# A two-layer graph kernel on one core: biases loaded as single rows and columns, one-row products for group 0's gate biases, weights ahead of group 1's x, and the last half stored from another queue

**Trace summary.** How to read it: one execution, slowest core, us unless ns; L and a number is a source line. 1 busy time by engine, 2 the same in 40 slices (tenths; PEclk the granted TensorE clock), 3 DMA queues, 4 the chain that set the end, 5 groups by cost and what they waited for, 6 DMA issues and landing times.

```text
span 145.4 us, 3735 instructions
## 1 busy us (share of the span) xinstructions
PE 134.4 (92%) x1045; PEld 120.6 (83%) x1045; DVE 122.2 (84%) x527; ACT 104.8 (72%) x286; POOL 113.0 (78%) x212
## 2 busy tenths in 40 slices
PE   7699969999999999999999999999999998999830
PEld 2379958989898989989898989898989896989620
DVE  0999988979998989899989999998789697898760
ACT  0556764475695987699789689885698958799910
POOL 8688799995969796999999896989698936763330
PEclk9999999999999999999999999999999999999997
DMA  3798270204220527040555500422002050023143
GB/s 88 214 297 216 77 198 21 72 2 144 77 74 0 144 78 215 0 128 24 144 146 149 147 0 0 137 82 77 0 5 71 3 147 5 0 72 108 51 119 94
DMA packets 26136, 13.17 MB, mean 91 GB/s; under 512 B 889, under 2 KB 26114, under 8 KB 26114
## 3 DMA queue, kind: packets, MB, share of 16 engines
q1 hardware_dynamic: 25830, 12.78, 30.7%
q10 hardware_dynamic: 284, 0.13, 0.3%
HBM read 8.72 MB, written 4.19 MB: 89 GB/s over the span
## 4 chain that ended last, share of the span: by engine, by line
PE 79%; POOL 5%; DVE 5%; issue 3%; DMA 2%; ACT 1%; POOLq 0%; DVEq 0%
PE b_agg L1191 9%; PE b_e L1222 9%; PE b_hg L1209 9%; PE b_turn L1113 9%; PE b_v L1200 9%; PE b_pv L1231 8%; PE b_hg L1168 8%; PE b_hg L1181 8%; PE b_v L1113 5%; DMA pool_of_tiles<-in_x 2%; PE b_hg L1178 2%; POOL pool_of_tiles L400 2%; POOL pool_of_tiles L416 1%; DVE bn L745 1%; PE b_hg L1154 1%
## 5 line engine op out<-in xcount | busy, mean ns | idle before, releaser
L745 DVE BATCH_NORM_STATS2 bn<-pool_of_tiles 128x6 f32<-128x128 f32 x128 | 27.6, 277 | 3.0 <-DMA pool_of_tiles<-in_x 2.6
L409 POOL TENSOR_SCALAR pool_of_tiles<-pool_of_tiles,neg_means,roots 128x128 f32<-128x128 f32 x60 | 28.1, 480 | 1.3
L400 POOL TENSOR_SCALAR pool_of_tiles<-pool_of_tiles,neg_means,roots 128x128 f32<-128x128 f32 x60 | 27.0, 463 | 0.5
L416 POOL TENSOR_TENSOR pool_of_tiles<-att,pool_of_tiles 128x512 f32<-128x512 f32 x15 | 19.0, 1273 | 6.6 <-ACT att L509 6.6
L379 POOL TENSOR_TENSOR roots<-variances,minus_half 128x8 f32<-128x8 f32 x13 | 21.3, 1641 | 0.0
L545 ACT ACTIVATE p<-logits,neg_max 128x128 f32<-128x128 f32 x64 | 20.5, 399 | 0.6 <-DVE neg_max L843 0.6
L1191 PEld LDWEIGHTS b_agg<-vals,onehot 128*128 128x128 f32 x128 | 15.9, 191 | 4.0 <-issue 3.8
L1231 PE MATMUL b_pv<-hW,pT 128*128 128x129 f32 x128 | 17.1, 276 | 1.0 <-ACT att L509 0.7
L509 ACT ACTIVATE att<-b_pv,rinv 128x128 f32<-128x128 f32 x60 | 17.1, 373 | 1.0 <-DVE rinv L865 1.0
L1191 PE MATMUL b_agg<-vals,onehot 128*128 128x128 f32 x128 | 17.1, 277 | 0.6 <-issue 0.6
L1209 PE MATMUL b_hg<-w_hw,pool_of_tiles 128*128 128x130 f32 x128 | 17.2, 276 | 0.0
(11 more groups left out here) (148 smaller groups left out, 273.8 us busy)
## 6 DMA issues: line engine op xcount, KB each, us to landing
adj<-in_adj SPq DMA_DIRECT2D x16, 256.0 KB, 2.9
pool_of_tiles<-in_x SPq DMA_DIRECT2D x15, 256.0 KB, 2.8
out<-pool_of_tiles SPq DMA_DIRECT2D x15, 256.0 KB, 2.3
out<-pool_of_tiles SPq DMA_DIRECT2D x2, 128.0 KB, 2.8
pool_of_tiles<-in_x ACTq DMA_DIRECT2D x1, 128.0 KB, 2.9
pool_of_tiles<-in_x SPq DMA_DIRECT2D x1, 128.0 KB, 2.6
W_loop<-in_L_gnn_W_loop SPq DMA_DIRECT2D x1, 64.0 KB, 2.1
Wg_loop<-in_L_gnn_Wg_loop SPq DMA_DIRECT2D x1, 64.0 KB, 2.0
```

The costliest lines, as they stand in the source:

```text
L400: ins = pool.tensor_scalar(graph(xn0[r], b), graph(x[g % X_RING], b), neg_means[m][:, 0, b:b + 1], rstd[0][m][:, b:b + 1], ALU.add, ALU.mult)
L409: ins = pool.tensor_scalar(graph(xn1[r], b), graph(x1[g % Y_RING], b), neg_means[r][:, 1, b:b + 1], rstd[1][r][:, b:b + 1], ALU.add, ALU.mult)
L745: ins = nc.vector.bn_stats(bn[k][r][:, b, :], graph(tile, b))
```

**Starting point.**

| | before |
|---|---|
| median of 3 runs | 147.43 us (147.39 to 147.52) |
| profiled execution | 147.22 us, span 145.4 us |
| TensorE busy | 134.4 us (92%), mean granted clock 0.995 |
| VectorE busy | 122.2 us (84%) |
| ScalarE busy | 104.8 us (72%) |
| GpSimd busy | 113.0 us (78%) |
| chain that ended last | TensorE 79%, GpSimd 5%, VectorE 5%, issue 3%, DMA 2%, ScalarE 1% |

**Task.**

```
h = relu(layernorm(x))
t = h @ W_loop.T
vals = (t + b_loop) * sigmoid(t @ Wg_loop.T + bg_loop)
x = x + relu(adj.T @ vals)                 # per graph
h = relu(layernorm(x))
h = h @ W_w.T + W_b;  q = h @ Q_w.T + Q_b;  k = h @ K_w.T + K_b
e = leaky_relu(q @ k.T / sqrt(128), 0.2);  e = -1e9 where adj == 0
x = x + relu(softmax(e) @ h)
```

**Modification.** The three bias rows `b_loop`, `bg_loop` and `W_b` come on one partition each, and `ones` spreads them over all rows in one product; `W_b`, `Q_b` and `K_b` also come as columns. Group 0's gates begin with one-row products of these rows, and the bf16 parts (of the gate bias alone) serve the later groups. GpSimd no longer negates the means, but subtracts them. W_w is loaded ahead of x of group 1, Q_w and K_w from ScalarE's queue; the score weights are turned ahead of group 0's x in place of two filling products. ScalarE's queue stores the last half of group 15. The orders of all four programs, and of loads and stores, are changed in many places by a step or a few; two examples stand at the end.

```diff
+        def load_rows(engine):
+            for k, name in enumerate(("L0_gnn_b_loop", "L0_gnn_bg_loop", "L1_gnn_W_b")):
+                engine.dma_start(bias_row[:, k * D:(k + 1) * D], row).then_inc(rows_in, 16)
+        def load_columns(engine):
+            engine.dma_start(W_wb[:, D:D + 1], t["L1_gnn_W_b"].unsqueeze(1)).then_inc(column_in, 16)
...
         def sync_program(sp, S):
             load_first_half(sp, S, 1)
-            load_gate_row(sp, 1)
             load_gate_weights(sp)
+            load_value_weights(sp)
             load_x(sp, S, 1)
-            load_score_weights(sp)
+            load_columns(sp)
             load_adj(sp, S, 0)
...
             store_last(sp, S, 0)
-            store_last(sp, S, 1)
...
         def both_deviations(pool, S, g):
-            pool.tensor_scalar(neg_means[r][:, :, :], moments[r][:, :, :, 0], -1.0, 0.0, ALU.mult, ALU.add)
...
+        def fold_rows(act):
+            act.wait_ge(rows_spread, 1)
+            nc.scalar.activation(rows[:, 0:D], b_pv[:, 4 * D:5 * D], ACT.Copy, scale=0.5)
+            nc.scalar.activation(rows[:, D:3 * D], b_pv[:, 5 * D:7 * D], ACT.Copy).then_inc(rows_moved, 1)
...
+        def bias_first_gates(pe, half):
+            pe.wait_ge(rows_in, 48)
+            nc.tensor.matmul(hg_view[:, two, 0:D], halves[:, :], bias_row[:, 0:D].unsqueeze(1).to_broadcast([1, 2, D]),
+                             start=True, stop=False)
+            nc.tensor.matmul(hg_view[:, two, D:2 * D], ones[:, :], bias_row[:, D:2 * D].unsqueeze(1).to_broadcast([1, 2, D]),
+                             start=False, stop=False)
+        def spread_rows(pe):
+            pe.wait_ge(rows_in, 48)
+            nc.tensor.matmul(b_pv[:, 4 * D:7 * D], ones[:, :], bias_row[:, :], start=True, stop=True).then_inc(rows_spread, 1)
...
         def tensor_program(pe, S):
             turn_gate_weights(pe)
-            keep_busy(2)
+            turn_score_weights(pe)
+            bias_first_gates(pe, 0)
+            spread_rows(pe)
             turn_first(pe, S, 0, half=0)
             gate_product(pe)
-            turn_score_weights(pe)
+            bias_first_gates(pe, 1)
             turn_first(pe, S, 0, half=1)
             pe.wait_ge(gates_folded, 3)
-            gates(pe, S, 0, half=0)
-            gates(pe, S, 0, half=1)
+            first_gates(pe, S, 0)
+            first_gates(pe, S, 1)
...
         def vector_program(dve, S):
             first_statistics(dve, S, 0, half=1)
-            fold_gate_rows(dve)
             first_norm(dve, S, 0, half=0)
             first_statistics(dve, S, 1)
             first_norm(dve, S, 0, half=1)
+            fold_turned(dve)
+            fold_gate_row(dve)
+            first_statistics(dve, S, 2)
             fold_gate_rest(dve)
-            fold_turned(dve)
-            first_statistics(dve, S, 2)
             gated_values(dve, S, 0, half=0)
...
@@ tensor_program, further down
             hw_product(pe, S, 15, half=0, hwS=15)
             v_product(pe, S, 15, half=1)
             weighted(pe, S, 13)
+            scores(pe, S, 15, half=0)
             hw_product(pe, S, 15, half=1, hwS=15)
-            scores(pe, S, 15, half=0)
...
@@ the core's own blocks
             def _(act):
                 load_first_half(act, main, 0)
-                load_gate_row(act, 0)
-                load_score_biases(act)
+                load_rows(act)
+                load_query_key_weights(act)
                 scalar_program(act, main)
+                store_last(act, main, 1)
```

More of the change, by code:

```diff
@@ L127, in build @@
         rstd = [[roots[r][:, k, :] for r in two] for k in two]
-        neg_means = [sb(f"neg_means{r}", [128, 2, PER]) for r in two]
         squares = sb("squares", [128, 2, GROUPS])
@@ L144, in build @@
         ones = sb("ones", [1, D])
[L145 to L149, removed]
+        halves = sb("halves", [1, D])
+        WgT = sb("WgT", [128, 128])
+        QKT = sb("QKT", [128, 2 * D])
+        AC = sb("AC", [128, 2, D + 1])
+        A, C = AC[:, 0, 0:D], AC[:, 1, 0:D]
+        a_col, c_col = AC[:, 0, D:D + 1], AC[:, 1, D:D + 1]
         w_hg = sb("w_hg", [128, 2 * D])
@@ L153, in build @@
         v_bias = sb("v_bias", [128, 1])
[L154 to L157, removed]
+        rows = sb("rows", [128, 2 * D + HW_COLS])
+        gate_rows = rows[:, 0:2 * D]
+        hw_row = rows[:, 2 * D:2 * D + HW_COLS]
+        rest = sb("rest", [128, D])
+        parts = sb("parts", [128, D], BF16)
         over = sb("over", [128, GROUPS])
@@ L205, in graph, with each_graph @@
             return tile[:, b * D:(b + 1) * D]
-        def twice(row):
-            return row.unsqueeze(1).to_broadcast([128, 2, row.shape[1]])
+        def each_graph(row, count=PER):
+            return row.unsqueeze(1).to_broadcast([128, count, row.shape[1]])
         def by_graph(tile):
@@ L221, in build @@
         products_in = sem("products_in")
-        scores_in = sem("scores_in")
+        column_in = sem("column_in")
+        score_columns_in = sem("score_columns_in")
+        rows_spread = sem("rows_spread")
+        rows_moved = sem("rows_moved")
         turned = sem("turned")
@@ L269, in load_gate_weights, with load_value_weights, load_query_key_weights @@
             sp.dma_start(Wg_loop[:, :], t["L0_gnn_Wg_loop"]).then_inc(weights_in, 16)
[L271 to L277, removed]
+        def load_rows(engine):
+            for k, name in enumerate(("L0_gnn_b_loop", "L0_gnn_bg_loop", "L1_gnn_W_b")):
+                row = t[name] if k < 2 else t[name].unsqueeze(0)
+                engine.dma_start(bias_row[:, k * D:(k + 1) * D], row).then_inc(rows_in, 16)
+        def load_value_weights(engine):
             engine.dma_start(W_wb[:, 0:D], t["L1_gnn_W_w"]).then_inc(products_in, 16)
+        def load_query_key_weights(engine):
             engine.dma_start(Q_w[:, :], t["L1_gnn_Q_w"]).then_inc(products_in, 16)
             engine.dma_start(K_w[:, :], t["L1_gnn_K_w"]).then_inc(products_in, 16)
-        def load_score_biases(engine):
-            for k, name in enumerate(("L1_gnn_W_b", "L1_gnn_Q_b", "L1_gnn_K_b")):
-                engine.dma_start(bias_row[:, k * D:(k + 1) * D], t[name].unsqueeze(0)).then_inc(scores_in, 16)
+        def load_columns(engine):
+            engine.dma_start(W_wb[:, D:D + 1], t["L1_gnn_W_b"].unsqueeze(1)).then_inc(column_in, 16)
+            engine.dma_start(W_wb[:, D + 1:D + 2], t["L1_gnn_Q_b"].unsqueeze(1)).then_inc(score_columns_in, 16)
+            engine.dma_start(W_wb[:, D + 2:D + 3], t["L1_gnn_K_b"].unsqueeze(1)).then_inc(score_columns_in, 16)
         def sync_program(sp, S):
             load_first_half(sp, S, 1)
-            load_gate_row(sp, 1)
             load_gate_weights(sp)
+            load_value_weights(sp)
             load_x(sp, S, 1)
-            load_score_weights(sp)
+            load_columns(sp)
             load_adj(sp, S, 0)
@@ L317, in sync_program @@
             load_adj(sp, S, 10)
+            load_x(sp, S, 14)
             store(sp, S, 3)
-            load_x(sp, S, 14)
             load_adj(sp, S, 11)
+            load_x(sp, S, 15)
+            store(sp, S, 4)
+            store(sp, S, 5)
             load_adj(sp, S, 12)
-            store(sp, S, 4)
-            load_x(sp, S, 15)
-            store(sp, S, 5)
             load_adj(sp, S, 13)
+            store(sp, S, 6)
+            store(sp, S, 7)
             load_adj(sp, S, 14)
-            store(sp, S, 6)
             load_adj(sp, S, 15)
-            store(sp, S, 7)
             store(sp, S, 8)
@@ L586, in scalar_program @@
             fold_gate_weights(act)
+            fold_rows(act)
+            relu_first(act, S, 0, half=0)
             fold_gate_product(act)
-            relu_first(act, S, 0, half=0)
             relu_first(act, S, 0, half=1)
@@ L605, in scalar_program @@
             relu_first(act, S, 3)
+            v_to_sbuf(act, S, 0)
             one_hot(act, S, 4)
-            v_to_sbuf(act, S, 0)
             gate_tanh(act, S, 3)
+            relu_second(act, S, 1)
             relu_first(act, S, 4)
-            relu_second(act, S, 1)
-            gate_tanh(act, S, 4)
+            mask(act, S, 2)
             v_to_sbuf(act, S, 1)
             exponentials(act, S, 0)
-            mask(act, S, 2)
+            gate_tanh(act, S, 4)
             pT_to_sbuf(act, S, 0)
+            relu_first(act, S, 5)
@@ L629, in scalar_program @@
+            mask(act, S, 4)
             v_to_sbuf(act, S, 3)
+            exponentials(act, S, 2)
             relu_second(act, S, 4)
-            exponentials(act, S, 2)
-            gate_tanh(act, S, 6)
             attention(act, S, 1)
             pT_to_sbuf(act, S, 2)
+            gate_tanh(act, S, 6)
             relu_first(act, S, 7)
-            mask(act, S, 4)
+            one_hot(act, S, 6)
+            one_hot(act, S, 7)
+            exponentials(act, S, 3)
+            v_to_sbuf(act, S, 4)
@@ L649, in scalar_program @@
             relu_second(act, S, 6)
+            attention(act, S, 3)
+            relu_first(act, S, 9)
```

(146 more changed lines are left out.)

335 lines of the change are left out of this document (154 added, 181 removed), and 1 row of the table NAMES.

**After the run.** The kernel now needs 19.4% more time.

| | before | after |
|---|---|---|
| median | 147.41 us | 175.68 us |
| ratio of the runs, 95% interval | | 1.194 (1.186 to 1.202) |
| profiled execution, span | 147.22 us, 145.4 us | 176.22 us, 174.4 us |
| TensorE busy, granted clock | 134.4 us, 0.995 | 144.9 us, 0.957 |
| GpSimd busy | 113.0 us | 150.3 us |

What follows compares the result with a forecast made beforehand. The prediction took TensorE to bound the kernel from about 30 us on. It summed 0.73 us at the start and 0.4 us at the end to 1.1 us, so 146.3 us, with a range of 145.2 to 147.4 us.

Steps and rivals of the forecast that it cites:

- the gain on GpSimd: At the chain's wait for GpSimd's roots and norms: the negation goes, 0.20 us and a gap of about 0.08 us.
- TensorE as the bound of the middle: From about 30 us on: TensorE, busy 30.00 of 30.00 us between 30 and 60 us, can at best stay full.
- the fold off the way: At the start, group 0: the bias-row fold moves behind VectorE's normalisation, which starts at 5.92 us; this gives 0.33 us.
- the one-row products: At the start: TensorE spreads rows and biases by them, mostly ahead of group 0's x, where it waits.
- The start's gain of 0.73 us: At the start: TensorE gets its steady work some 0.73 us earlier.
- earlier gated values: At the start, on VectorE: gated values, at 11.33 us behind folding work now half as wide, gain 0.45 us.
- The last store: At the end: a queue of its own starts the second store, else near 141.80 us, about 0.4 us sooner.
- The strongest way to the other side: Middle or group 15's tail: a reordered step makes TensorE wait, 1.5 us over the gain, about 147.9 us; slower: chance 0.10.

**Why the prediction was wrong.**

The prediction said 146.3 us; the kernel took 175.68 us. The main cause is one kind of instruction on GpSimd: its normalisation subtracts the mean and multiplies, where it had added a negated mean and multiplied. One such instruction on 128x128 values takes 792 ns (median) instead of 447 ns, and there are 120 of them. With this part alone put into the kernel before, it took 172.44 us; with this part alone taken out of the change, 151.92 us.

**The step that failed first: the gain on GpSimd.** The prediction counted the negation that goes, 0.28 us with its gap, and gave the normalisation itself no term, so that subtracting was taken to cost what adding had cost. Nothing in the page of before could price the subtracting form on GpSimd: VectorE had run that form, two of 128x128 in 0.59 us, but GpSimd never had. A variant that adds the mean from the same place took 453 ns for one and 151.95 us (one run), so the operation sets the price, not the operand. The Trainium skill says (GPSIMD Engine Reference, section 2.1, Instruction dispatch) that this engine finds an instruction's routine in a table of its microcode, with no hardware decode, and that the routine of its example, an add of two tensors, is an ordinary loop. A price that changes with the operation at equal operands, 453 to 792 ns, fits that, but no run here looks into the routine.

**The step that failed with it: TensorE as the bound of the middle.** It was full from 30 to 60 us, and the prediction kept it so. Worked out from the durations, a group costs GpSimd eight normalisations, one root of 1.64 us, one sum of 1.27 us and two small steps of 0.2 us: 8 x 0.447 + 3.3 = 6.9 us before and, with one small step less, 8 x 0.792 + 3.1 = 9.4 us after. Before, with TensorE full from 30 us on, the 13 roots of whole groups came 7.33 us apart on average (from 15.91 to 103.86 us), so GpSimd had only some 0.4 us a group to spare. After, they come 9.40 us apart (from 19.50 to 132.33 us), which is GpSimd's own 9.4 us: the bound changed engine. TensorE waits 20.0 us for GpSimd after, and before its longest wait for it was 1.2 us. Over the twelve intervals the slower pace makes 24.9 us, about what this part alone costs (172.44 against 146.87 us for the kernel before).

**The start: the fold off the way, right; the one-row products, wrong.** The change moves the folding of the bias rows behind VectorE's first normalisation, for which the prediction gave 0.33 us: group 0 is normalised from 5.57 us in place of 5.92 us, 0.35 us earlier. The prediction then took the one-row products of the biases to be nearly free, since TensorE waits ahead of group 0's x. They are not. They run from 6.48 us on, x is ready at 6.17 us (5.57 + 0.60), and TensorE turns it only at 8.18 us, where it had done so at 6.57 us. And behind them TensorE's granted clock fell to 0.50 and the eight gate products took 3.62 us, against 2 x 1.03 us before. With the negation back, spreading the same products over 128 partitions took the time from 151.92 to 146.58 us, and the gate products to 1.89 us. Putting back the filling products alone took it to 148.76 us, and the clock still fell, to 0.50 from 10 to 12 us. So the one-row products are the second cause, worth about 5 us beside the adding form. The filling (eight products that start at 1.69 us in place of 1.05 us, and two that the change leaves out) bears on the same loss: put back, it gives 3.2 us with one-row products, and 0.4 us with products over 128 partitions (146.58 to 146.20 us). What of a one-row product lowers the clock, no run shows. The Trainium skill says (TensorE: Matmul & The Clock Gate, What's actually happening) that the lower rate is the default and that a monitor of the engine's activity raises it. The traces agree that what TensorE does sets its clock; they add that a trace that shows it busy, 2.00 of 2.00 us from 6 to 12 us, doesn't tell which level it gets.

**The start's gain of 0.73 us: not there even at the upper clock.** Of it, 0.45 us were for earlier gated values and 0.28 us for the negation that goes. With the adding form (and so its negation), the filling and the bias products over 128 partitions, the 0.45 us could show, and do not: the gated values start at 11.46 us (11.33 us before), the relational product of group 0 at 12.36 us (12.19 us before), and TensorE's wait for GpSimd, behind which its steady work begins, ends at 21.77 us (21.69 us before). The trace shows two things ahead of them. TensorE takes the turns of the score weights and the bias products first, and turns group 0's x at 7.64 us (6.57 us before) though it is ready at 5.96 us (5.36 + 0.60); so the gate products start at 9.17 us (8.52 us before). And VectorE has the last steps of the gate fold, from 10.67 us, ahead of the gated values, whose first tanh is done at 10.63 us (10.26 + 0.37).

**The last store: right in size.** A gain of 0.4 us was predicted. From the last sum to the end of the span it was 4.0 us in the kernel before and 3.8 us in the one with the subtraction alone; with the second queue it is 3.7 us in the change and 3.2 to 3.7 us in its variants. One reading under it was off: the second store was put near 141.80 us, at half of the 1.45 us, and the trace of before has it start at 142.1 us, 0.7 us behind its data. With its own queue it starts when its data is there, and about half of these 0.7 us reach the end of the span.

**The strongest way to the other side** was named as a reordered step that makes TensorE wait, 147.9 us (its own terms, 146.3 and 1.5 us, make 147.8 us). TensorE did wait, but not for a reordered step: with the new orders kept and the adding form back it is busy 30.00 of 30.00 us from 60 to 90 us. With both causes taken out, the rest of the change takes 146.20 us, 0.996 of the kernel before (0.992 to 0.999). That this lies near the forecast of 146.3 us does not bear out its sum, in which the start's 0.73 us was the larger part.

**What to carry to other kernels.**

An instruction on GpSimd that is rewritten to an equal formula is a new instruction: price it on that engine, in that pair of operations, before it runs 120 times, the more so where the engine's work per group (6.9 us here) lies close to the pace of the groups (7.33 us). Leave a small preparing step such as a negation where it is if it keeps the main instruction in its cheap form. Where TensorE's early products serve to keep its clock up, look at the durations behind any product that replaces them, above all products of one partition.

**What the runs showed of the hardware that was not expected.**

- GpSimd's two-step scalar instruction on 128x128 fp32 takes about 447 to 453 ns (medians) as add and multiply, and 792 to 800 ns as subtract and multiply, with the same scalar operands.
- Products of one partition and products of 128 partitions with the same columns left TensorE at different clocks: the eight gate products behind them took 3.62 us and 1.89 us.
- The clock column can miss a change of level: it read 1.00 through a start whose gate products took the 3.62 us that they take at 0.50.
